# One tile and one block per step: 806 groups of one step in place of 416 groups of two in a four-layer graph kernel

## The chip, the cores and the metric

The kernel runs on one core of a Trainium2 chip, in one launch. The metric is the device time of the launch in microseconds (us); the median of three runs of the kernel before is 5292.45 us (5291.46 to 5300.0).

## What is computed

Four graph layers follow each other over 3125 nodes of 128 features and 100,000 edges sorted by their destination `dst`. Each layer normalises the nodes, gives every edge a weight (a softmax over the edges of a destination in layers 0, 1 and 3, a degree factor in layer 2), and sums the weighted rows of the source nodes into the destination. Cut to what matters here:

```python
m = h[src] * a[:, None]                                   # a row of 128 for each edge, times its weight
h_new = jax.ops.segment_sum(m, dst, num_segments=N)       # one head in layer 0
agg = jax.ops.segment_sum(attn[:, :, None] * xp[row2], col2, num_segments=n)   # three heads in layer 1
agg = jax.ops.segment_sum(h[src] * norm, dst, num_segments=N)                  # layer 2
out = jax.ops.segment_sum(p[src] * att[:, :, None], tgt, num_segments=N)       # eight heads of 16 in layer 3
```

## The kernel before

**Steps and groups.** Edges are cut into tiles of 128, nodes into NB = 25 blocks of 128. Since `dst` is sorted, a tile belongs to one block or to two neighbouring ones. A step is one tile seen by one block: its 128 source rows are gathered (one indirect DMA, issued by GpSimd), scaled by the weights, and multiplied by a one-hot matrix (edge by node of the block), which gives a sum for the block's 128 nodes. Two steps are a group (`GROUP`, L41). Both belong to the same block, and TensorE adds the second to the first in PSUM, so that VectorE adds one sum per group to the block's accumulator in SBUF. A block with an odd number of steps gets one that is empty. L50 to L52 give 415 groups as an upper bound, rounded to 832 steps.

**The plan.** Ahead of layer 0 VectorE and TensorE work out, for each group, its block, and for each step, its tile (L330 to L415). The block numbers stand in `blk_reg`, one row of integers. Steps behind the last one that is needed get the last tile number there is (L411), which is a tile of padding.

**The pass over the steps.** `row_pass(L, W)` (L709) runs once per layer; W is 133, 390, 128 and 136 columns in layers 0 to 3. Steps are worked off in bodies of 32 (`BODY`), bodies in 8 hands of 4 steps (`HAND`). There are 26 bodies: 24 in a loop of two bodies per turn (`loop`, L770), and two written out behind it, whose addresses are constants. Five engines each have a program of their own:

- GpSimd (L796) gathers the 32 rows of a body into one of two ring buffers (`gath`, and a part of `A2`, which the profile shows as A), one body ahead of the others. A hand's places are written again when the hand of two bodies before has been used (`rows_used`, and in layer 1 `dve_rows`; in layer 2 `flushed`). In layer 2 the rows of the first body are gathered in the pass, too.
- ScalarE (L882, L889) scales the rows in layers 0 and 1, and works out the weights of the next body.
- VectorE writes four one-hot matrices per hand (`hot`, L928), scales some rows (`weigh`, L1071, in layer 1; all of them, L1074, in layer 3), adds the sums of the hand to the accumulator (L1098), and does the next body's maxima and scores in stages spread over the hands. The first stage waits until all 32 rows of the next body have landed (L943, L946, L1012). It stands behind the adds of hand 1 of a body in layers 0 and 1, behind those of hand 3 in layer 3, and is not there in layer 2. Behind the one-hots of hand 0 the accumulator is rescaled (`scale_acc`, L1034).
- TensorE (L1175) multiplies four steps per hand and then signals `multiplied`. In layers 0, 1 and 3 it also turns small tiles for the stages.

**The adds.** For each group VectorE loads the block number from `blk_reg` into a register (`group_block`, L1058), waits until the add before has ended (`flushed`, L1097), and adds:

```python
b = group_block(i, h * GPH + g)
a = acc[:, bass.ds(b, 1), :].rearrange("p o w -> p (o w)")
dve.wait_ge(flushed, i * (HANDS * GPH) + h * GPH + g + 2 * HANDS * GPH)
dve.tensor_tensor(a, a, ps[:, (h % DEPTH) * GPH + g, 0:W], ALU.add).then_inc(flushed, 1)
```

**PSUM.** With `GPH` = 2 groups per hand and `DEPTH` = 2 hands in flight, sums take four of the eight banks, one bank for each group. TensorE starts hand h when the adds of hand h-2 have ended (L1163). The stages use banks 4 to 7.

**Order of the work.** It is written out by hand; within an engine it is program order, between engines semaphores.

Of the kernel before, what the change touches and what calls it, by code (L numbers as in the profile page):

```python
# [18 lines left out]
I32 = mybir.dt.int32  # L19
ALU = mybir.AluOpType  # L20
# [3 lines left out]
P = 128  # L24
# [3 lines left out]
NB = -(-N // P)  # L28
# [9 lines left out]
H3 = 8  # L38
C3 = D // H3
K2 = 8  # L40
GROUP = 2  # L41
BODY = 32
HAND = 4
DVE_STEPS = 2
# [5 lines left out]
GROUPS_NEEDED = (TILES + NB - 1 + NB * (GROUP - 1)) // GROUP  # L50
STEPS = BODY * (-(-GROUPS_NEEDED * GROUP // BODY))
GROUPS = STEPS // GROUP  # L52
NCH = 8
CH = STEPS // NCH
ACCW = H1 * D + 2 * H1
# [6 lines left out]
def build_gnn(nc, x, src, dst, edge_attr, L0_mask, L0_W, L0_attn, L1_W, L1_We, L1_as, L1_ad, L1_ae,  # L62
              L1_gb, L1_lW, L1_lb, L1_g, L1_b, L2_W, L2_b, L2_Wd, L2_bd, L3_Wp, L3_Ws, L3_as, L3_at, out):
    ctx = ExitStack()
    with ctx:
# [242 lines left out]
        last_f = A1[0:1, 3 * EC:4 * EC]  # L308
        before = A1[0:NB, 4 * EC:5 * EC]
        in_or_after = A1[0:NB, 5 * EC:5 * EC + GROUPS]  # L310
        by_step = A1[0:NB, 6 * EC:6 * EC + STEPS].rearrange("p (g i) -> p g i", i=GROUP)
        group_no = A1[:, 8 * EC:8 * EC + GROUPS]
        plan = A1[:, 9 * EC:9 * EC + 64]
        plan_i = A1[:, 9 * EC + 64:9 * EC + 128].bitcast(I32)
        step_no = A1[:, 9 * EC + 128:9 * EC + 128 + NCH]
        diff = A1[:, 9 * EC + 160:9 * EC + 160 + P]
        coef = A1[:, 9 * EC + 320:9 * EC + 322]
        tile_i = sb("tile_i", [P, NCH], I32)
        block_lo = sb("block_lo", [P, NCH])

# [11 lines left out]
        with nc.Block() as block:  # L332
# [22 lines left out]
            @block.tensor  # L355
            def _(pe):
                pe.wait_ge(plan_ready, 1)
                for q in range(2):
                    mm = pe.matmul(ps[0:NB, q, 0:EC // 2], ones[0:1, 0:NB], last_f[:, q * EC // 2:(q + 1) * EC // 2],
                                   start=True, stop=True)  # L360
                mm.then_inc(plan_done, 1)
                pe.wait_ge(plan_ready, 2)
                pe.matmul(ps[0:NB, 2, 0:1], tri[0:NB, 0:NB], plan[0:NB, 4:5], start=True, stop=True).then_inc(plan_done, 1)
                pe.wait_ge(plan_ready, 3)
                pe.matmul(ps[0:NB, 3, 0:1], diff[0:NB, 0:NB], plan[0:NB, 6:7], start=True, stop=True).then_inc(plan_done, 1)
                pe.wait_ge(plan_ready, 4)
                pe.matmul(ps[0:1, 4, 0:GROUPS], ones[0:NB, 0:1], in_or_after, start=True, stop=True)
                for c in range(NCH):
                    mm = pe.matmul(ps[0:CH, 5, 2 * c:2 * c + 2], by_step.rearrange("p g i -> p (g i)")[:, c * CH:(c + 1) * CH],
                                   coef[0:NB, :], start=True, stop=True)  # L370
                mm.then_inc(plan_done, 1)
            @block.vector
            def _(dve):
# [13 lines left out]
                    link(dve, dve.tensor_reduce(plan[0:NB, 2 + k:3 + k], before, AX.X, ALU.add))  # L387

                link(dve, dve.tensor_tensor(plan[0:NB, 5:6], plan[0:NB, 3:4], plan[0:NB, 2:3], ALU.subtract))
                link(dve, dve.tensor_scalar(plan_i[0:NB, 0:1], plan[0:NB, 5:6], 2.0, None, ALU.add))  # L390
                link(dve, dve.tensor_scalar(plan_i[0:NB, 1:2], plan_i[0:NB, 0:1], 1, None, ALU.arith_shift_right))
                dve.tensor_copy(plan[0:NB, 4:5], plan_i[0:NB, 1:2]).then_inc(plan_ready, 1)
                dve.wait_ge(plan_done, 2)
                link(dve, dve.tensor_copy(plan[0:NB, 7:8], ps[0:NB, 2, 0:1]))
# [9 lines left out]
                link(dve, dve.tensor_scalar(in_or_after, group_no[0:NB, :], plan[0:NB, 7:8], None, ALU.is_ge))  # L404
                dve.tensor_copy(by_step, in_or_after.unsqueeze(2).broadcast_to([NB, GROUPS, GROUP])).then_inc(plan_ready, 1)
                dve.wait_ge(plan_done, 4)
                dve.tensor_scalar(blk_reg[:], ps[0:1, 4, 0:GROUPS], -1.0, None, ALU.add)
                counts = ps[0:CH, 5, 0:2 * NCH].rearrange("p (c two) -> p c two", two=2)
                dve.tensor_scalar(block_lo[0:CH, :], counts[:, :, 0], float(P), -float(P), ALU.mult, ALU.add)
                link(dve, dve.tensor_tensor(plan[0:CH, 16:16 + NCH], counts[:, :, 1], step_no[0:CH, :], ALU.add))  # L410
# [298 lines left out]
        def row_pass(L, W):  # L709
# [57 lines left out]

            nmul = {0: D, 1: H1 * D, 2: 0, 3: D}[L]

            def loop(eng, body):  # L770

                with eng.Fori(0, BODIES // 2 - 1) as u:
                    for q in range(2):
                        body(u * 2 + q, q, False)
                for q in range(2):
                    body(BODIES - 2 + q, q, q == 1)

            with nc.Block() as block:
                @block.gpsimd
                def _(pool):  # L780
                    def body(i, q):
                        pool.wait_ge(idx_copied, i + 1)
                        pool.sem_inc(pool_turns, 1)
                        for h in range(HANDS):

                            if L == 2:
                                pool.wait_ge(flushed, i * (HANDS * GPH) + (h + 1) * GPH)
                            else:
                                pool.wait_ge(rows_used, i * HANDS + h + 1)
                            pool.sem_inc(pool_turns, 1)  # L790
                            if L == 1:
                                pool.wait_ge(dve_rows, i * HANDS + h + 1)
                                pool.sem_inc(pool_turns, 1)
                            for j in range(HAND):
                                s = h * HAND + j
                                pool.indirect_dma_start(ring[q][:, s, 0:width], None, table,  # L796
                                                        bass.IndirectOffsetOnAxis(ap=idx_ring[:, q, s:s + 1], axis=0)).then_inc(rows_of[q][h], 16)
# [24 lines left out]
                def _(act):  # L822
# [34 lines left out]

                    def body(i, q, last):
                        if L == 2:
                            for h in range(HANDS):  # L860
                                act.wait_ge(rows_of[q][h], (i + 2 - q) * (8 * HAND))
                                act.sem_inc(act_turns, 1)
                        else:
                            act.wait_ge(weights_ready, i + 1)
                            act.sem_inc(act_turns, 1)
# [7 lines left out]
                                 idx_step[:, min(i + 2, BODIES) * BODY:min(i + 2, BODIES) * BODY + BODY]).then_inc(idx_copied, 1)  # L873
                        if L == 2:
                            return
                        for h in range(HANDS):
                            act.wait_ge(multiplied, i * HANDS + h + 1)
                            act.sem_inc(act_turns, 1)
                            slot = (h % SLOTS) * HAND
# [22 lines left out]
                def _(dve):  # L902
# [29 lines left out]
                        return WS[:, i * BODY:(i + 1) * BODY, k0:k1] if isinstance(i, int) else WS[:, bass.ds(i * BODY, BODY), k0:k1]  # L932

                    def rows_landed(i, q):
                        for h in range(HANDS):
                            dve.wait_ge(rows_of[q][h], (i + 2 - q) * (8 * HAND))


# [138 lines left out]
                        ins.then_inc(dve_rows if L == 1 else rows_used, 1)  # L1077

                    def body(i, q, last):
                        for h in range(HANDS):  # L1080
                            ahead = h + LEAD
                            if L in (1, 3) and ahead < HANDS:
                                weigh(i, q, ahead)
# [5 lines left out]
                            for g in range(GPH):  # L1089
# [5 lines left out]
                                        dve.wait_ge(acc_scaled, (i + 1) * (2 if L == 3 else 3))  # L1095

                                dve.wait_ge(flushed, i * (HANDS * GPH) + h * GPH + g + 2 * HANDS * GPH)  # L1097
                                dve.tensor_tensor(a, a, ps[:, (h % DEPTH) * GPH + g, 0:W], ALU.add).then_inc(flushed, 1)  # L1098
                            if h in stages[L] and not last:
                                stages[L][h](i + 1, 1 - q)  # L1100

# [10 lines left out]
                def _(pe):  # L1112
# [44 lines left out]
                    stages[1] = stages[0]  # L1157

                    def body(i, q, last):
                        for h in range(HANDS):  # L1160
                            pe.wait_ge(hot_ready, i * HANDS + h + 1)

                            pe.wait_ge(flushed, i * (HANDS * GPH) + (h + 1 + 2 * HANDS - DEPTH) * GPH)  # L1163
                            if L == 2:
                                pe.wait_ge(rows_of[q][h], (i + 2 - q) * (8 * HAND))
                            else:
# [5 lines left out]
                            for j in range(HAND):  # L1172
                                s = (h % SLOTS) * HAND + j
                                rhs = ring[q][:, h * HAND + j, 0:D] if L == 2 else row_slots(s, 1)[0][1][:, 0, 0:W]
                                mm = pe.matmul(ps[:, (h % DEPTH) * GPH + j // GROUP, 0:W], hots[s], rhs,  # L1175
                                               start=(j % GROUP == 0), stop=(j % GROUP == GROUP - 1))
                            mm.then_inc(multiplied, 1)
                            if h in stages[L] and not last:
# [616 lines left out]
```

## Time and profile before

| what | value |
|---|---|
| median of three runs | 5292.45 us |
| profiled execution, first to last instruction | 5318.6 us |
| GpSimd busy | 3356.5 us, 63% |
| TensorE busy (matmul) | 2353.8 us, 44% |
| VectorE busy | 2347.4 us, 44% |
| ScalarE busy | 1195.5 us, 22% |
| pass of layer 0, first gather to last add | 404 to 1491 us |
| pass of layer 1 | 1658 to 2751 us |
| pass of layer 2 | 2862 to 3918 us |
| pass of layer 3 | 4186 to 5288 us |

The profiled execution took 5318.6 us, 26 us (0.5%) more than the median. Engines are PE (TensorE), PEld (its weight loads), DVE (VectorE), ACT (ScalarE), POOL (GpSimd) and SP (the sync engine); L1098 is line 1098 of the kernel. Instructions that load registers, count or wait are not counted as busy: their time is seen only as idle time ahead of the next instruction. One fp32 matmul of the program is two records of PE.

### The profile page before, as it was taken

Reading aid. Unit: us, or ns where it says so; the run is one execution under the profiler, and the core shown is the slowest. Engines: PE = TensorE matmul, PEld = TensorE weight load, DVE = VectorE, ACT = ScalarE, POOL = GpSimd, SP = SyncE. Lnnn points to the kernel's source line nnn. Section 1 sums busy time; section 2 is a strip of 40 time slices with the busy share of each in tenths; the row PEclk is TensorE's granted clock in tenths of the full one; section 3 lists DMA queues with packets and bytes.
Section 4 is the critical chain, followed back from the end, with each engine's and each line's share of the span. In section 5 each row is a group of like instructions: output and inputs, shape, how many; then the busy total and the mean of one; then the engine's idle time right before and its main releaser. Section 6 shows DMA issues by size and latency. Waiting matters only on the chain. (4 is left out here: it accounts for less than half of the span.)

```text
span 5318.6 us, 58477 instructions
## 1 busy us (share of the span) xinstructions
PE 2353.8 (44%) x8604; PEld 1750.6 (33%) x8604; DVE 2347.4 (44%) x8901; ACT 1195.5 (22%) x4279; POOL 3356.5 (63%) x3428
## 2 busy tenths in 40 slices
PE   0332444444422666666673444444451244344444
PEld 0232433433321333333342333333321233333333
DVE  0312333333344666666674222222255444455455
ACT  0011322322212666666660000000031000000000
POOL 0107777777625777777723777777723677777773
PEclk9985555555555888888885555555575555555555
DMA  2132222222313222222221222222221322222222
GB/s 73 45 79 54 55 55 54 55 55 54 50 49 84 55 54 55 54 55 55 55 18 37 53 53 53 53 53 53 53 28 49 83 54 53 53 53 53 53 53 37
DMA packets 146004, 284.49 MB, mean 53 GB/s; under 512 B 61199, under 2 KB 83484, under 8 KB 144873
## 3 DMA queue, kind: packets, MB, share of 16 engines
q0 software_dynamic: 112064, 234.72, 20.6%
q1 hardware_dynamic: 31817, 40.62, 2.6%
q10 hardware_dynamic: 1808, 6.40, 0.3%
q14 instruction: 294, 2.41, 0.2%
q8 instruction: 21, 0.34, 0.0%
HBM read 257.91 MB, written 24.80 MB: 53 GB/s over the span
## 5 line engine op out<-in xcount | busy, mean ns | idle before, releaser
L796 POOL DMA_INDIRECT A<-table,idx_ring x1664 | 1617.9, 972 | 533.2 <-issue 470.5
L796 POOL DMA_INDIRECT gath<-table,idx_ring x1536 | 1498.4, 976 | 468.3 <-issue 442.7
L1175 PE MATMUL ps<-weighted,onehot 128*128 128x133 f32 (+2 forms) x4160 | 1162.5, 451 | 484.7 <-DVE onehot L928 240.6
L1175 PEld LDWEIGHTS ps<-weighted,onehot 128*128 128x128 f32 x4160 | 893.5, 294 | 699.9 <-issue 434.6
L1098 DVE TENSOR_TENSOR A<-A,ps 128x133 f32 (+3 forms) x1664 | 596.0, 358 | 1193.7 <-PE ps L1175 585.8
L928 DVE TENSOR_SCALAR onehot<-iota_row,dst_step 128x128 f32<-128x128 f32 x2932 | 652.0, 292 | 89.3 <-issue 81.8
L882 ACT COPY weighted<-weights 128x20 f32<-128x20 f32 (+2 forms) x520 | 110.1, 212 | 1615.9 <-PE ps L1175 1589.3
L597 POOL DMA_INDIRECT gath<-table,idx_step x128 | 150.6, 1176 | 448.9 <-ACTq L673 202.4
L1175 PE MATMUL ps<-gath,onehot 128*128 128x128 f32 x832 | 213.2, 438 | 327.3 <-DMA gath<-table,idx_ring 274.5
L1175 PE MATMUL ps<-A,onehot 128*128 128x128 f32 x832 | 212.8, 437 | 316.0 <-DMA A<-table,idx_ring 316.0
L1175 PE MATMUL ps<-a_edge,wbuf 128*128 128x390 f32 x624 | 297.1, 624 | 83.0 <-DVE A L1098 80.2
L1175 PEld LDWEIGHTS ps<-gath,onehot 128*128 128x128 f32 x832 | 185.2, 328 | 355.1 <-issue 231.8
L1175 PEld LDWEIGHTS ps<-A,onehot 128*128 128x128 f32 x832 | 185.2, 327 | 343.7 <-issue 334.0
L889 ACT ACTIVATE weighted<-gath,weights 128x128 f32<-128x128 f32 x936 | 289.9, 388 | 0.0
L889 ACT ACTIVATE weighted<-A,weights 128x128 f32<-128x128 f32 x936 | 289.9, 388 | 0.0
L1123 PE MATMUL ps<-ident,topped 128*32 128x128 f32 x104 | 30.2, 393 | 574.0 <-DVE topped L943 391.8
L872 ACT COPY idx_ring<-idx_step 128x32 int32 (+1 forms) x104 | 22.6, 218 | 1074.0 <-DMA A<-table,idx_ring 527.0
L1123 PEld LDWEIGHTS ps<-ident,topped 128*32 128x32 f32 x104 | 10.3, 118 | 599.3 <-issue 597.8
L1307 POOL DMA_INDIRECT seeds<-A,seed_idx x50 | 48.1, 963 | 252.4 <-DVEq L1652 150.2
L1175 PEld LDWEIGHTS ps<-a_edge,wbuf 128*128 128x128 f32 x624 | 140.3, 240 | 187.8 <-issue 147.5
L1149 PE MATMUL ps<-ident,last_max 128*1 128x128 f32 x26 | 9.7, 371 | 399.5 <-DVE last_max L1014 399.5
L1149 PEld LDWEIGHTS ps<-ident,last_max 128*1 128x1 f32 x26 | 2.1, 79 | 406.6 <-issue 406.6
(322 smaller groups left out, 2765.2 us busy)
## 6 DMA issues: line engine op xcount, KB each, us to landing
A<-table,idx_ring POOLq DMA_INDIRECT x1664, 2.6
gath<-table,idx_ring POOLq DMA_INDIRECT x1536
edge_rows<-A SPq DMA_DIRECT2D x3, 3136.0 KB, 9.9
A<-seeds SPq DMA_DIRECT2D x2, 3136.0 KB, 10.9
A<-in_edge_attr_dram ACTq DMA_DIRECT2D x14, 444.5 KB
borders<-runs SPq DMA_DIRECT2D x52, 64.0 KB, 1.8
seeds<-A SPq DMA_DIRECT2D x1, 3236.0 KB
gath<-table,idx_step POOLq DMA_INDIRECT x128
```

What stands on the lines that cost most here:

```text
L597: pool.indirect_dma_start(gath[:, s, 0:tables[L].shape[1]], None, tables[L], bass.IndirectOffsetOnAxis(ap=idx_step[:, s:s + 1], axis=0)).t ...
L796: pool.indirect_dma_start(ring[q][:, s, 0:width], None, table, bass.IndirectOffsetOnAxis(ap=idx_ring[:, q, s:s + 1], axis=0)).then_inc(row ...
L872: act.copy(idx_ring[:, q, :], idx_step[:, bass.ds(i * BODY + 2 * BODY, BODY)] if not isinstance(i, int) else idx_step[:, min(i + 2, BODIES ...
L882: act_last = act.copy(part[:, :, nmul:W], weights[:, q, first:first + part.shape[1], 0:W - nmul])
L889: act_last = act.activation(row_slots(slot + j, 1)[0][1][:, 0, k * D:(k + 1) * D], ring[q][:, s, 0:D], ACT.Copy, scale=weights[:, q, s, k: ...
L928: last = dve.tensor_scalar(hots[(h % SLOTS) * HAND + j], iota_row[:], col, None, ALU.is_equal)
L1098: dve.tensor_tensor(a, a, ps[:, (h % DEPTH) * GPH + g, 0:W], ALU.add).then_inc(flushed, 1)
L1123: mm = pe.transpose(ps[0:BODY, 4, k * P:(k + 1) * P], topped[:, :, k], ident[:])
L1149: pe.transpose(ps[0:1, 4, 0:P], last_max[:, 0:1], ident[:]).then_inc(turned, 1)
L1175: mm = pe.matmul(ps[:, (h % DEPTH) * GPH + j // GROUP, 0:W], hots[s], rhs, start=(j % GROUP == 0), stop=(j % GROUP == GROUP - 1))
L1307: pool.indirect_dma_start(seeds, bass.IndirectOffsetOnAxis(ap=seed_idx[:, b:b + 1], axis=0), seed_vals[:, b, :], None).then_inc(done, 16)
```

## The change

GROUP becomes 1. A step is a group of its own: 806 steps are needed (782 tiles and 24 borders between blocks), and no block gets an empty one. The number of bodies stays 26 and the arrays keep 832 steps, but every engine works only 2 hands (8 steps) of the last body. `GPH` becomes 4, so VectorE adds four sums per hand to the accumulator, and TensorE starts and stops each product by itself. In layers 0, 2 and 3 two sums share a PSUM bank. In layer 1 a sum takes a bank, so there is one hand in flight: matmul j of a hand waits for the add of step j of the hand before.

```diff
-GROUP = 2
+GROUP = 1
...
+LAST_HANDS = -(-(GROUPS_NEEDED * GROUP - (STEPS - BODY)) // HAND)
...
-                pe.matmul(ps[0:1, 4, 0:GROUPS], ones[0:NB, 0:1], in_or_after, start=True, stop=True)
+                for k in range(2):
+                    pe.matmul(ps[0:1, 6 + k, 0:GROUPS // 2], ones[0:NB, 0:1], in_or_after[:, k * (GROUPS // 2):(k + 1) * (GROUPS // 2)], start=True, stop=True)
...
-                dve.tensor_scalar(blk_reg[:], ps[0:1, 4, 0:GROUPS], -1.0, None, ALU.add)
+                dve.tensor_scalar(blk_reg[:].rearrange("p (k g) -> p k g", k=2), ps[0:1, 6:8, 0:GROUPS // 2], -1.0, None, ALU.add)
...
+            def group_sums(h, g):
+
+                if L == 1:
+                    return ps[:, g, 0:W]
+                k = (h % DEPTH) * GPH + g
+                return ps[:, k // 2, (k % 2) * 256:(k % 2) * 256 + W]
+
+            def hands_of(i):
+
+                return LAST_HANDS if isinstance(i, int) and i == BODIES - 1 else HANDS
...
-                        for h in range(HANDS):
+                        for h in range(hands_of(i)):
...
-                                dve.tensor_tensor(a, a, ps[:, (h % DEPTH) * GPH + g, 0:W], ALU.add).then_inc(flushed, 1)
+                                dve.tensor_tensor(a, a, group_sums(h, g), ALU.add).then_inc(flushed, 1)
...
-                            pe.wait_ge(flushed, i * (HANDS * GPH) + (h + 1 + 2 * HANDS - DEPTH) * GPH)
+                            if L != 1:
+                                pe.wait_ge(flushed, i * (HANDS * GPH) + (h + 1 + 2 * HANDS - DEPTH) * GPH)
...
-                                mm = pe.matmul(ps[:, (h % DEPTH) * GPH + j // GROUP, 0:W], hots[s], rhs,
+                                if L == 1:
+                                    pe.wait_ge(flushed, i * (HANDS * GPH) + (h - 1 + 2 * HANDS) * GPH + j + 1)
+                                mm = pe.matmul(group_sums(h, j // GROUP), hots[s], rhs,
                                                start=(j % GROUP == 0), stop=(j % GROUP == GROUP - 1))
```

The loops over hands of GpSimd, ScalarE, VectorE (also in the wait for landed rows) and TensorE all take `hands_of(i)`. In the plan the places of some arrays move, and the rounding of a block's number of steps is written with GROUP.

## Rows read from the trace of the kernel before

**Rows 1.** The page's part 1: busy time, share of the span and instructions, by engine

```profile
PE 2353.8 (44%) x8604; PEld 1750.6 (33%) x8604; DVE 2347.4 (44%) x8901; ACT 1195.5 (22%) x4279; POOL 3356.5 (63%) x3428
```

**Rows 2.** Groups by line and form: gathers, steady stretches of layers 0, 1, 2, 3

```profile
L796 POOL DMA_INDIRECT A<-table,idx_ring x384 | 366.7, 955 | 117.1 <-issue 113.8 <-ACT weighted L889 3.4
...
L796 POOL DMA_INDIRECT A<-table,idx_ring x405 | 394.1, 973 | 123.5 <-issue 119.2 <-DVE a_edge L1071 2.4 <-DVE weighted L1071 0.6
...
L796 POOL DMA_INDIRECT gath<-table,idx_ring x384 | 363.7, 947 | 117.1 <-issue 100.0 <-DVE A L1098 17.1
...
L796 POOL DMA_INDIRECT A<-table,idx_ring x405 | 411.3, 1016 | 123.5 <-issue 123.2 <-DVE weighted L1074 0.3
```

**Rows 3.** VectorE's waits in layers 0 (600:1300), 1 (1800:2600), 2 (3000:3800), 3 (4350:5100)

```profile
DVE topped L943 <- DMA gath<-table,idx_ring: 135.4, 9, 15.5
DVE topped L943 <- DMA A<-table,idx_ring: 101.8, 9, 11.5
...
DVE scores L946 <- DMA gath<-table,idx_ring: 76.7, 10, 8.5
...
DVE scores L946 <- DMA A<-table,idx_ring: 43.2, 9, 6.0
...
DVE A L1098 <- PE ps L1175: 418.5, 149, 3.7
...
DVE scores L1012 <- DMA gath<-table,idx_ring: 145.6, 9, 16.4
DVE scores L1012 <- DMA A<-table,idx_ring: 118.0, 9, 13.2
```

**Rows 4.** Timeline of VectorE: second adds of a hand, loop, layers 0 and 1

```profile
819.68 0.30 DVE L1098 TENSOR_TENSOR A<-A,ps 128x133 f32 x1 [0.63 <-DVE A L1098]
...
2022.02 0.56 DVE L1098 TENSOR_TENSOR A<-A,ps 128x390 f32 x1 [0.36 <-DVE A L1098]
```

**Rows 5.** Groups by line and form: adds of layer 3, stretch 4200:5240

```profile
L1098 DVE TENSOR_TENSOR A<-A,ps 128x136 f32 x392 | 114.8, 293 | 120.8 <-DVE A L1098 110.0 <-DVE A L1039 5.7 <-PE ps L1175 0.4
```

**Rows 6.** Timeline, layer 0: second body's rows landed; last body's rows landed; its end

```profile
481.18 0.19 DVE L943 COPY topped<-A 128x32 f32<-128x32 f32 x1 [24.31 <-DMA A<-table,idx_ring]
...
1459.22 0.19 DVE L943 COPY topped<-A 128x32 f32<-128x32 f32 x1 [23.05 <-DMA A<-table,idx_ring]
...
1473.57 0.29 DVE L1098 TENSOR_TENSOR A<-A,ps 128x133 f32 x1 [0.47 <-DVE A L1098]
...
1490.42 0.29 DVE L1098 TENSOR_TENSOR A<-A,ps 128x133 f32 x1 [0.45 <-DVE A L1098]
```

**Rows 7.** Timeline, layer 1: the same places

```profile
1712.14 0.26 DVE L946 TENSOR_TENSOR scores<-A 128x96 f32<-128x96 f32 x1 [16.86 <-DMA A<-table,idx_ring]
...
2703.46 0.26 DVE L946 TENSOR_TENSOR scores<-A 128x96 f32<-128x96 f32 x1 [14.42 <-DMA A<-table,idx_ring]
...
2750.18 0.56 DVE L1098 TENSOR_TENSOR A<-A,ps 128x390 f32 x1 [0.20 <-DVE A L1098]
```

**Rows 8.** Timeline of TensorE in layer 1 at its two clocks, and windows of both

```profile
2001.72 2.80 PE L1175 MATMUL ps<-a_edge,wbuf 128*128 128x390 f32 x4
2004.32 2.80 PE L1175 MATMUL ps<-scan_tmp,wbuf 128*128 128x390 f32 x4
...
2007.23 2.89 PE L1175 MATMUL ps<-weighted,onehot 128*128 128x390 f32 x8
...
2000.00:2004.00 4.00, 2.87 (x7) 1.82 (x8) 3.29 (x12) 0.72 (x3) 3.08 (x4) 0.50 0.28 60
...
1800.00:2600.00 800.00, 545.94 (x1536) 283.21 (x1534) 516.33 (x1927) 495.11 (x1803) 609.73 (x625) 0.87 0.25 55
```

**Rows 9.** Timeline, layer 3: the same places as in layer 0

```profile
4233.82 0.42 DVE L1012 TENSOR_TENSOR scores<-A 128x256 f32<-128x256 f32 x1 [22.85 <-DMA A<-table,idx_ring]
...
5253.75 0.42 DVE L1012 TENSOR_TENSOR scores<-A 128x256 f32<-128x256 f32 x1 [23.81 <-DMA A<-table,idx_ring]
...
5287.27 0.29 DVE L1098 TENSOR_TENSOR A<-A,ps 128x136 f32 x1 [0.47 <-DVE A L1098]
```

**Rows 10.** Layer 2: last gather and last add (timeline), and the page's landing times

```profile
3904.15 0.96 POOL L796 DMA_INDIRECT A<-table,idx_ring  x1 [0.30 <-issue]
...
3917.42 0.29 DVE L1098 TENSOR_TENSOR A<-A,ps 128x128 f32 x1 [0.47 <-DVE A L1098]
...
A<-table,idx_ring POOLq DMA_INDIRECT x1664, 2.6
```

More of the change, by code:

```diff
@@ L310, in build_gnn @@
         in_or_after = A1[0:NB, 5 * EC:5 * EC + GROUPS]
[L311 to L317, printed above, removed]
+        by_step = A1[0:NB, 7 * EC:7 * EC + STEPS].rearrange("p (g i) -> p g i", i=GROUP)
+        group_no = A1[:, 9 * EC:9 * EC + GROUPS]
+        plan = A1[:, 11 * EC:11 * EC + 64]
+        plan_i = A1[:, 11 * EC + 64:11 * EC + 128].bitcast(I32)
+        step_no = A1[:, 11 * EC + 128:11 * EC + 128 + NCH]
+        diff = A1[:, 11 * EC + 160:11 * EC + 160 + P]
+        coef = A1[:, 11 * EC + 320:11 * EC + 322]
         tile_i = sb("tile_i", [P, NCH], I32)
@@ L389, in _ @@
                 link(dve, dve.tensor_tensor(plan[0:NB, 5:6], plan[0:NB, 3:4], plan[0:NB, 2:3], ALU.subtract))
-                link(dve, dve.tensor_scalar(plan_i[0:NB, 0:1], plan[0:NB, 5:6], 2.0, None, ALU.add))
-                link(dve, dve.tensor_scalar(plan_i[0:NB, 1:2], plan_i[0:NB, 0:1], 1, None, ALU.arith_shift_right))
+                link(dve, dve.tensor_scalar(plan_i[0:NB, 0:1], plan[0:NB, 5:6], float(GROUP), None, ALU.add))
+                link(dve, dve.tensor_scalar(plan_i[0:NB, 1:2], plan_i[0:NB, 0:1], GROUP - 1, None, ALU.arith_shift_right))
                 dve.tensor_copy(plan[0:NB, 4:5], plan_i[0:NB, 1:2]).then_inc(plan_ready, 1)
@@ L859, in body @@
                         if L == 2:
-                            for h in range(HANDS):
+                            for h in range(hands_of(i)):
                                 act.wait_ge(rows_of[q][h], (i + 2 - q) * (8 * HAND))
@@ L875, in body @@
                             return
-                        for h in range(HANDS):
+                        for h in range(hands_of(i)):
                             act.wait_ge(multiplied, i * HANDS + h + 1)
@@ L934, in rows_landed @@
                     def rows_landed(i, q):
-                        for h in range(HANDS):
+                        for h in range(hands_of(i)):
                             dve.wait_ge(rows_of[q][h], (i + 2 - q) * (8 * HAND))
@@ L1079, in body @@
                     def body(i, q, last):
-                        for h in range(HANDS):
+                        for h in range(hands_of(i)):
                             ahead = h + LEAD
@@ L1159, in body @@
                     def body(i, q, last):
-                        for h in range(HANDS):
+                        for h in range(hands_of(i)):
                             pe.wait_ge(hot_ready, i * HANDS + h + 1)
-                            pe.wait_ge(flushed, i * (HANDS * GPH) + (h + 1 + 2 * HANDS - DEPTH) * GPH)
+                            if L != 1:
+                                pe.wait_ge(flushed, i * (HANDS * GPH) + (h + 1 + 2 * HANDS - DEPTH) * GPH)
                             if L == 2:
```

## The prediction

> **What bounds the kernel now.** I read the busy times of the engines first, then the groups by line in a steady stretch of each pass, then VectorE's waits, then the timeline of VectorE. POOL is the busiest engine by far [rows 1]. In the steady part of each pass it issues gathers without a pause: between two there are only the 0.3 us of its own issue [rows 2]. A gather costs (366.7 + 117.1) / 384 = 1.260 us in layer 0, 1.278 in layer 1, 1.252 in layer 2 and 1.320 in layer 3, so a body of 32 takes 40.3, 40.9, 40.1 and 42.3 us. VectorE meets this pace once per body, where it waits for the next body's rows [rows 3]: (135.4 + 101.8) / 18 = 13.2 us in layer 0, (76.7 + 43.2) / 19 = 6.3 us in layer 1 and (145.6 + 118.0) / 18 = 14.6 us in layer 3. In layer 2 it waits for TensorE, which waits for rows: 418.5 us in 800 us, 21 us per body. The reader is to see that VectorE's busy share of 44% says little. Its own work, with all the gaps that nobody else causes, takes 40.3 - 13.2 = 27.1 us per body in layer 0, 34.6 in layer 1, 19.1 in layer 2 and 27.6 in layer 3. These are the numbers to which the change adds.
>
> **What an extra add costs.** VectorE gets two more adds per hand, 16 per body. The second add of a hand starts 0.63 us after the end of the first in layer 0, where an add takes 0.30 us; in layer 1 it starts 0.36 us after it, where an add takes 0.56 us [rows 4]. Both come to 0.92 or 0.93 us from end to end. So the pace is not set by the add but by what stands ahead of it: the block number's load into a register, the address, the wait. I take 0.92 us for each added one, 14.7 us per body, in all four layers. The nearest other row is layer 3's [rows 5]: (114.8 / 392) + (110.0 / 196) = 0.85 us, since half of the 392 adds are second ones. There eight instructions queued ahead of the adds sometimes hide a part of it. They can't hide the third and the fourth. Bounds: 0.85 and 0.97 us. In the two bodies written out, with constant addresses, it is 0.47 + 0.29 = 0.76 us [rows 6].
>
> **The steady bodies.** VectorE's own body becomes 27.1 + 14.7 = 41.8 us in layer 0 (POOL 40.3), 34.6 + 14.7 = 49.3 in layer 1 (POOL 40.9), 33.8 in layer 2 (POOL 40.1), 42.3 in layer 3 (POOL 42.3). VectorE becomes the bound in layer 1 by far and in layer 0 by a little, it draws level in layer 3, and in layer 2 the extra adds fit into its waits for TensorE. Where VectorE is the bound, POOL waits for free places in the ring; it is a body ahead, so its rows still land in time.
>
> **Layer 1's TensorE.** Its matmul j now waits for the add of step j. At 2.4 GHz a hand of four takes 2.89 us, and four at 1.2 GHz take 5.4 us (2001.72 to 2007.12) [rows 8]. After the last add of a hand, only the last matmul is left at the higher clock, about 1.1 us with its weight loads, and VectorE needs some 1.5 us for its two weighings and four one-hots meanwhile: hidden. At the lower clock the four run from the first add's end for 5.4 us, 1.4 us past the point at which VectorE could go on. Now one stretch of some 5 us per body runs at the lower clock, behind the wait for rows (granted clock 0.50 there, 0.87 over the pass [rows 8]). That wait goes, but gaps of several us at the rescaling stay. I charge 0.8 us per body (0 to 5, see the rivals): 50.1 us.
>
> **Sum by pass.** From "second body's rows landed" to "last body's rows landed" there are 24 bodies; VectorE then has the rest of body 24 and body 25 to do.
> - Layer 0 [rows 6]: 481.18 + 24 x 41.8 = 1484.4 in place of 1459.22, +25. From there it was 31.5 us to the end. The six hands left of body 24 took 14.6 us (to 1473.86); 12 more adds of 0.76 make 23.7, the rescaling and two hands of four adds about 9.5: 33.2, +2. Together +27.
> - Layer 1 [rows 7]: 1712.14 + 24 x 50.1 = 2914.5 in place of 2703.46, +211. The rest was 47.3 us; with 12 more adds but six hands of some 3.4 us less it becomes about 43, -4. Together +207.
> - Layer 3 [rows 9]: 4233.82 + 24 x 42.3 = 5249.0 in place of 5253.75, -5 (the last rows landed late, which goes with the steps cut off). The rest falls from 33.8 to about 29 us, -4. Together -9.
> - Layer 2 [rows 10]: 24 gathers of 1.252 us fall away at the end, -30. The last gather's issue came 13.6 us ahead of the last add's end; with a landing of 2.6 us, the four matmuls (2 us) and four adds (2.6 us) it is 7.5, -6. Together -36. This is the gain that the change would have in every pass without the adds.
> - The plan: two operations and one matmul over 832 columns in place of 416, an estimated +2.
>
> Also moved: ScalarE's and POOL's work per step is the same, and the PSUM halves cost nothing as long as TensorE writes two banks while VectorE reads two others. Sum: 27 + 207 - 9 - 36 + 2 = +191 us. Against the profiled span of 5318.6 that is about 5510; against the median of 5292.45, which is 26 us less, 5483.
>
> **Rivals.**
> - *The clock stays low in layer 1* (0.15). TensorE now works in pieces between adds, and each gap may drop it to 1.2 GHz. Then a hand costs 5.4 + 0.56 + 0.3 = 6.3 us where VectorE alone would need 4.9, and only the hands with long stages hide it: some 4.5 us more per body than the 50.1, 24 x 4.5 = +108: 5590. Against it: busy stretches already bring the clock to 2.4 GHz within a pass that waits every body. The Trainium skill says of the array's clock (TensorE: Matmul & The Clock Gate, Part 1) that it is throttled by default and that activity releases it; by that rule the denser stream at the low clock would free it again.
> - *The register work is partly hidden* (0.13). If the added adds cost 0.75 us, layer 1's body is 46.6 us (with no clock loss), and layers 0 and 3 stay with POOL: 24 x 3.5 = 84 and some 30 us less: 5370.
> - *Faster: an extra add costs only its busy time* (0.05). If VectorE's sequencer could load the numbers ahead, layer 0 and 3 would need 31.8 and 32.3 us per body, far under POOL, and end about 27 and 28 us sooner; layer 2 gains 37; layer 1 needs 34.6 + 16 x 0.56 = 43.6 us, +47. With +2, the sum is -43: 5249. It decides where the cost per add in layer 1 falls below some 0.67 us (0.56 + 43 / (24 x 16)). Against it: the same 0.92 us for short and for long adds [rows 4]. The Trainium skill (Advanced Engine Details and Errata, Engine Queue Depths) gives VectorE a queue of 8 instructions, so by that rule the loads would run ahead; but its page Vector Engine (DVE) Microarchitecture Reference (1.2) has each instruction's semaphore wait issued before it is decoded, and here such a wait stands between any two adds.
> - *Anything else*, such as more gaps while longer loop code is read (0.01 beyond the range).
>
> **How the numbers follow.** The forecast has 0.66. Its own range, with 0.85 to 0.97 us per add and 0 to 2 us of clock, is about 5410 to 5545. The range of 8 in 10 goes up to the clock's rival with a margin and down to the half-hidden one: 5380 to 5620. Faster by over 0.2% (about what a measurement of this kernel can tell from no change) is 0.05, within 0.2% 0.01, slower 0.94.
>
> **What the profile after would show.** In layer 1 VectorE's wait for rows (L946) is gone, POOL is idle behind L1071 or L889, and a body takes about 50 us; the granted clock says how much TensorE adds. In layer 0 L943 has hardly a wait, with 42 us per body; in layer 3 L1012 waits under 2 us; layer 2 ends some 36 us sooner after its start. Adds within a hand stand 0.92 us apart. The prediction is wrong if the third and fourth adds stand closer than that, if L946 still waits, or if layer 1's granted clock is near 0.5.

## The result, and the profile after

The kernel after took 5502.61 us (median of 4 runs, 5498.68 to 5512.25), the kernel before 5291.95 us (4 runs) beside it: a ratio of 1.0398, 95% interval 1.0383 to 1.0413, +211 us. The forecast was 5483 us, slower, with VectorE the new bound of layers 0 and 1.

Busy times (first the page's part 1, then the adds' row of part 5):

```profile
PE 2505.0 (46%) x8414; PEld 1727.6 (31%) x8414; DVE 2886.2 (53%) x10345; ACT 1171.8 (21%) x4175; POOL 3233.0 (59%) x3332
...
L1111 DVE TENSOR_TENSOR A<-A,ps 128x133 f32 (+3 forms) x3232 | 1159.0, 359 | 1708.6 <-DVE A L1111 1328.4
```

POOL is still the busiest engine by busy time, and yet it no longer sets the pace of layers 0 and 1: VectorE's adds (L1111, L1098 before) are busy for 1159 us and have 1709 us of idle time ahead of them, most of it behind the add before. The timeline of VectorE answers to [rows 6, 7, 9, 10]: in layers 0, 1 and 3 the second body's rows, the last body's rows, and the last add; in layer 2 the first gather and the last add. The fences below are layers 0, 1, 2 and 3 in this order. The first line of layer 2's is the kernel before's first gather there, which [rows 10] lack.

```profile
476.11 0.19 DVE L956 COPY topped<-A 128x32 f32<-128x32 f32 x1 [20.85 <-DMA A<-table,idx_ring]
...
1480.55 0.18 DVE L956 COPY topped<-A 128x32 f32<-128x32 f32 x1
...
1511.31 0.29 DVE L1111 TENSOR_TENSOR A<-A,ps 128x133 f32 x1 [0.47 <-DVE A L1111]
```

```profile
1733.46 0.26 DVE L959 TENSOR_TENSOR scores<-A 128x96 f32<-128x96 f32 x1 [11.92 <-DMA A<-table,idx_ring]
...
2945.74 0.25 DVE L959 TENSOR_TENSOR scores<-A 128x96 f32<-128x96 f32 x1
...
2986.22 0.56 DVE L1111 TENSOR_TENSOR A<-A,ps 128x390 f32 x1 [0.20 <-DVE A L1111]
```

```profile
2863.50 0.95 POOL L597 DMA_INDIRECT gath<-table,idx_step  x1 [168.75 <-SPq L778]
...
3096.89 0.94 POOL L599 DMA_INDIRECT gath<-table,idx_step  x1 [206.10 <-SPq L791]
...
4115.02 0.29 DVE L1111 TENSOR_TENSOR A<-A,ps 128x128 f32 x1 [0.47 <-DVE A L1111]
```

```profile
4431.29 0.42 DVE L1025 TENSOR_TENSOR scores<-A 128x256 f32<-128x256 f32 x1 [15.71 <-DMA A<-table,idx_ring]
...
5438.81 0.42 DVE L1025 TENSOR_TENSOR scores<-A 128x256 f32<-128x256 f32 x1
...
5465.99 0.30 DVE L1111 TENSOR_TENSOR A<-A,ps 128x136 f32 x1 [0.46 <-DVE A L1111]
```

The last body's rows now stand without a bracket in all three: VectorE found them landed. From these rows, over 24 bodies:

| pass | body, predicted | body, measured | whole pass, predicted | measured | against before_again |
|---|---|---|---|---|---|
| layer 0 | 41.8 us | 41.85 us | +27 us | +26.0 us | +27.5 us |
| layer 1 | 50.1 us | 50.5 us | +207 us | +214.7 us | +223.2 us |
| layer 2 | POOL's pace | POOL's pace | -36 us | -35.8 us | -33.3 us |
| layer 3 | 42.3 us | 41.98 us | -9 us | -18.7 us | -13.1 us |

These bodies are means over 24, and the last of them, which is written out, is shorter: 38.0 us in layer 0, 46.6 in layer 1, 37.3 in layer 3. The 23 ahead of it take 42.0, 50.7 and 42.2 us. In layer 0 they alternate between 40.4 and 43.8 us, since every second body holds the loop's turn, at which VectorE is idle for some 3.2 us.

The spans give 5496.9 - 5318.6 = +178.3 us: the passes' +186.2 and -8 between them. The medians differ by 211, because the profiled execution of before was itself 26 us above its median. A second profiled execution of the same kernel (before_again, below) took 5296.2 us. Of the 22 us between the two, 18 lie inside the passes, 8.5 of them in layer 1. Against it the passes come to +204.3 us (last column) and the spans to +200.7.

What VectorE waits for (us in total, times, longest) in layer 1, 1800:2900, 22 bodies; then two rows of POOL's waits there; then one row each of VectorE's for layers 0 (600:1400) and 3 (4600:5300):

```profile
DVE A L1111 <- DVE A L1111: 181.5, 498, 0.7
DVE A L1111 <- PE ps L1191: 35.2, 43, 1.9
DVE a_edge L1084 <- issue: 30.8, 11, 3.1
DVE A L1111 <- issue: 24.0, 61, 0.6
```

```profile
POOL A L809 <- ACT weighted L902: 50.9, 11, 4.7
POOL gath L809 <- DVE a_edge L1084: 46.7, 26, 3.5
```

```profile
DVE topped L956 <- issue: 1.9, 10, 0.2
```

```profile
DVE scores L1025 <- DMA gath<-table,idx_ring: 0.3, 1, 0.3
```

The waits for rows of [rows 3] (13, 6 and 15 us per body) are gone in all three passes. In layer 1 POOL waits for places in the ring instead, and in layer 0 too (37 us in 800 behind ScalarE's L902). In layer 3 it hardly does (3.6 us in 700): there the two engines are level. Layer 1's window (busy us of PE, PEld, DVE, ACT, POOL, then the granted clock) shows POOL at 60% busy where it was at 76% [rows 8], and the clock at 0.84:

```profile
1800.00:2900.00 1100.00, 754.78 (x1688) 311.10 (x1687) 758.11 (x2468) 559.48 (x2023) 661.64 (x691) 0.84 0.20 44
```

The adds themselves, in the timeline of VectorE: in the loop in layer 0, in a written-out body of layer 0, and in the loop in layer 1.

```profile
830.32 0.29 DVE L1111 TENSOR_TENSOR A<-A,ps 128x133 f32 x1 [0.61 <-DVE A L1111]
831.23 0.29 DVE L1111 TENSOR_TENSOR A<-A,ps 128x133 f32 x1 [0.61 <-DVE A L1111]
...
1482.18 0.29 DVE L1111 TENSOR_TENSOR A<-A,ps 128x133 f32 x1 [0.47 <-DVE A L1111]
1482.94 0.29 DVE L1111 TENSOR_TENSOR A<-A,ps 128x133 f32 x1 [0.47 <-DVE A L1111]
...
2203.61 0.56 DVE L1111 TENSOR_TENSOR A<-A,ps 128x390 f32 x1 [0.34 <-DVE A L1111]
2204.52 0.56 DVE L1111 TENSOR_TENSOR A<-A,ps 128x390 f32 x1 [0.35 <-DVE A L1111]
```

They start 0.91 us apart in the loops, a 0.29 us add as well as a 0.56 us one, and 0.76 us apart with constant addresses. What VectorE's sequencer (the part that reads its instructions, DVEq) does for a block number has rows of its own, with the shortest, median and longest time of one in ns:

```profile
L1074 DVEq FUSED_REGOPS  x3740: 46/190/210, 445.2 to 5465.6; - x197
L1074 DVEq TENSOR_LOAD <-blk_reg x3284: 296/303/566, 445.3 to 5465.3; - x194
L1074 DVEq SEQ_ASSERT  x3284: 23/23/35, 446.1 to 5465.8; - x194
```

A load (0.30 us) and the two instructions that check the number against its bounds (0.19 and 0.02 us) are 0.52 us of the 0.91.

### The profile page after: what moved, and what is told of

The parts are those of the page before. It is cut to its first block and busy times, and to the rows that moved or that the text cites. A ratio compares the mean times of both kernels' runs of the same rounds, so it can differ in the third digit from the quotient of the medians.

```text
span 5496.9 us, 69102 instructions
## 1 busy us (share of the span) xinstructions
PE 2505.0 (46%) x8414; PEld 1727.6 (31%) x8414; DVE 2886.2 (53%) x10345; ACT 1171.8 (21%) x4175; POOL 3233.0 (59%) x3332
## 5 line engine op out<-in xcount | busy, mean ns | idle before, releaser
L1111 DVE TENSOR_TENSOR A<-A,ps 128x133 f32 (+3 forms) x3232 | 1159.0, 359 | 1708.6 <-DVE A L1111 1328.4
L809 POOL DMA_INDIRECT A<-table,idx_ring x1568 | 1510.9, 964 | 612.1 <-issue 434.6
L809 POOL DMA_INDIRECT gath<-table,idx_ring x1536 | 1481.9, 965 | 607.5 <-issue 432.3
L1191 PE MATMUL ps<-weighted,onehot 128*128 128x133 f32 (+2 forms) x4048 | 1276.9, 484 | 1064.6 <-DVE A L1111 546.5
L941 DVE TENSOR_SCALAR onehot<-iota_row,dst_step 128x128 f32<-128x128 f32 x2844 | 634.0, 298 | 71.1 <-issue 66.6
L1191 PE MATMUL ps<-a_edge,wbuf 128*128 128x390 f32 x600 | 317.1, 645 | 130.6 <-DVE A L1111 130.3
L902 ACT ACTIVATE weighted<-gath,weights 128x128 f32<-128x128 f32 x936 | 289.9, 388 | 0.0
L902 ACT ACTIVATE weighted<-A,weights 128x128 f32<-128x128 f32 x892 | 276.2, 388 | 0.0
L1191 PEld LDWEIGHTS ps<-a_edge,wbuf 128*128 128x128 f32 x600 | 114.3, 225 | 282.8 <-DVE A L1111 258.4
L902 ACT ACTIVATE a_edge<-gath,weights 128x128 f32<-128x128 f32 x364 | 111.8, 388 | 0.0
L1087 DVE TENSOR_TENSOR weighted<-gath,weights 128x128 f32<-128x128 f32 x416 | 92.9, 284 | 33.3 <-issue 31.1
L1191 PE MATMUL ps<-scan_tmp,wbuf 128*128 128x390 f32 x200 | 109.5, 669 | 0.0
```

The lines of the kernel that those rows point to most:

```text
L902: act_last = act.activation(row_slots(slot + j, 1)[0][1][:, 0, k * D:(k + 1) * D], ring[q][:, s, 0:D], ACT.Copy, scale=weights[:, q, s, k: ...
L941: last = dve.tensor_scalar(hots[(h % SLOTS) * HAND + j], iota_row[:], col, None, ALU.is_equal)
L1087: ins = dve.tensor_tensor(slot[:, 0:D].rearrange("p (k c) -> p k c", c=C3), ring[q][:, s, 0:D].rearrange("p (k c) -> p k c", c=C3), weight ...
L1111: dve.tensor_tensor(a, a, group_sums(h, g), ALU.add).then_inc(flushed, 1)
L1191: mm = pe.matmul(group_sums(h, j // GROUP), hots[s], rhs, start=(j % GROUP == 0), stop=(j % GROUP == GROUP - 1))
```

## The experiments

Ratios are against the kernel before, run beside each on the same chip, with a 95% interval. Its medians were 5299.75 us beside cut_only, no_cut and loads_ahead, 5301.4 beside no_checks, ahead_no_checks, warm and one_hand, and 5288.89 beside the rest, so runs of different groups compare better by their ratios. The theory: **each add pays for the instructions of its block number** (a register load, two instructions that compare the number with its bounds, called comparisons below, address arithmetic, a wait: six between two adds, seven with the add itself), and the pass pays that where VectorE binds. Rivals: the lost time is TensorE's, from one hand in flight or from its clock; or it comes from the cut.

**before_again** is the kernel before, once more.

> The kernel before, unchanged, once more under the profiler. The profiled execution of before took 5318.6 us where its other runs took 5290 to 5300. If its surplus of 26 us belongs to that one execution, this one's span lies near 5292; if the profiler costs this kernel 26 us each time, it lies near 5318 again.

5298.1 us, span 5296.2 us. The surplus of the first profiled execution was its own, and the difference of medians is the one to explain.

**cut_only** and **no_cut** part the change in two. cut_only keeps groups of two and works 5 hands of the last body (818 steps are needed with groups of two); no_cut is the kernel after with all 8 hands.

```diff
+                return 5 if isinstance(i, int) and i == BODIES - 1 else HANDS
...
-LAST_HANDS = -(-(GROUPS_NEEDED * GROUP - (STEPS - BODY)) // HAND)
+LAST_HANDS = BODY // HAND
```

> The kernel before with groups of two, and 5 hands in place of 8 in the last body (818 steps are needed with these edges). No add is added. Theory that the cut is worth what it takes off POOL's stream and off the end of a pass: layer 2 12 gathers of 1.25 us and some 5 us of late landings, -20; layers 0 and 3 lose VectorE's last wait (13 to 15 us), the late landing (8 to 9) and three hands of 2.3 us, about -27 and -30; layer 1 -6, -7 and three hands of 3.3 us, about -22. Sum -99: 5193 us. Rival: the late landings at the end of a pass have nothing to do with the steps cut off, and stay: about -70, 5222 us.

> The changed kernel with all 8 hands in the last body, as before: the adds alone. Theory: layer 2 +36, layers 0 and 1 six hands of some 4 and 5 us each, +24 and +29, layer 3 six hands of 4.2 us and the late rows, +33. Sum +122: 5625 us. Rival, that the cut is hidden behind VectorE in layers 0, 1 and 3 and costs nothing to undo there: 5539 us.

cut_only: 5207.0 us (5203.65 to 5209.02), ratio 0.9828 (0.9811 to 0.9844). no_cut: 5639.19 us (5637.89 to 5639.86), 1.0642 (1.0624 to 1.066). So the cut is worth 92 us with 3 hands gone, and 5639 - 5503 = 137 us (129 by the ratios) with 6 gone. Groups of one alone cost 340 us; no_cut was expected at 5625 us, and its rival at 5539 is out. cut_only gained a little less than the 99 us of its theory, and more than its rival's 70. The twelve gathers that it takes out of each pass are 12 x (1.26 + 1.278 + 1.252 + 1.32) = 61 us. Beside before_again's trace, rows at the end land some 16 us sooner beyond that (last section), and what VectorE does behind the last rows of layers 0, 1 and 3 is 21 us shorter.

**one_hand** gives layer 1 of the kernel before its new order in TensorE: one hand of sums in flight, a wait for the group's add before each group.

```diff
+                return ps[:, g if L == 1 else (h % DEPTH) * GPH + g, 0:W]
...
+                            if L != 1:
+                                pe.wait_ge(flushed, i * (HANDS * GPH) + (h + 1 + 2 * HANDS - DEPTH) * GPH)
...
+                                if L == 1 and j % GROUP == 0:
+                                    pe.wait_ge(flushed, i * (HANDS * GPH) + (h - 1 + 2 * HANDS) * GPH + j // GROUP + 1)
```

> The kernel before (groups of two), but in layer 1 only one hand of sums in flight: a group's first matmul waits for the add of the same group of the hand before. No add is added. Theory, that VectorE's slack of 6.3 us per body hides this: within 0.3% of before, 5290 to 5310 us. Rival, that giving up the second hand in flight is itself a main part of what layer 1 lost: 50 us or more over before.

5315.85 us (5308.54 to 5318.73), 1.0028 (1.0016 to 1.0039): +15 us, within the 0.3% expected, though over the 5310. VectorE's waits in its layer 1 (1800:2600) show why so little:

```profile
DVE A L1102 <- PE ps L1182: 100.5, 79, 3.7
...
DVE scores L950 <- DMA gath<-table,idx_ring: 35.4, 10, 4.7
```

The coupling costs VectorE about 5 us per body at the adds, and its waits for rows shrink from 6.3 us per body to 1.8. A body still takes 41.3 us, and 12 us more are spent behind the last rows. Under POOL's pace the coupling was paid out of slack. That alone doesn't clear it in the kernel after, where there is no slack; there all waits for TensorE in layer 1 are 1.76 us per body (next section), at most 42 of the 211 us.

**loads_ahead** is the kernel after with one load of a hand's four block numbers at the hand's start. All waits stay.

```diff
+                        return nc.values_load_multi_w_load_instructions(cols, engines=[mybir.EngineType.DVE], min_val=0, max_val=NB - 1)[1]
...
+                            blocks = group_blocks(i, h)
...
-                                b = group_block(i, h * GPH + g)
+                                b = blocks[g]
```

> The changed kernel, but VectorE loads the four block numbers of a hand with one load at the hand's start, ahead of its weighings and one-hots, in place of one load ahead of each add. The waits between the adds stay. Theory, that register work between the adds sets their pace of 0.91 us: adds stand some 0.7 us apart in layer 1 and 0.5 in the others, VectorE's body falls to some 42 us in layer 1 and below POOL's in layers 0 and 3; about 5230 us (5180 to 5290). Rival, that the wait for the add before sets the pace: still 0.9 us apart, 5480 to 5510 us.

5527.75 us (5524.76 to 5532.9), 1.0435 (1.0418 to 1.0453). This was a **miss by 300 us**. VectorE's timeline in layer 1, then in layer 0:

```profile
2202.27 2.67 DVE L1117 TENSOR_TENSOR A<-A,ps 128x390 f32 x4 [0.24 <-DVE A L1069]
2206.10 0.48 DVE L1089 TENSOR_SCALAR a_edge<-gath,weights 128x128 f32<-128x128 f32 x2 [1.16 <-issue]
...
822.42 0.88 DVE L941 TENSOR_SCALAR onehot<-iota_row,dst_step 128x128 f32<-128x128 f32 x4 [1.74 <-issue]
```

The adds did close up: four in 2.67 us are 0.70 us apart, with the wait between them still there. But 1.2 to 1.7 us of idle time named "issue" now stand at the hand's start, where the load and its eight comparisons are (two per number). So the wait was not what spaced the adds, and moving the same instructions away from the adds doesn't hide them. In layer 0 it paid all the same: a body fell to 39.9 us, POOL's pace, as expected. In layer 1 it rose to 52.0 us and in layer 3 to 42.9. The Trainium skill (Advanced Engine Details and Errata, Engine Queue Depths) gives VectorE a queue of 8 instructions; from that one could expect a block of instructions ahead of short operations to be run through while the queue empties. The rows differ: the block is 0.34 us of load and 4 x (0.18 + 0.02) us of comparisons at the medians, 1.2 us in all, and 1.2 us or more of idleness stand there.

**no_checks** leaves every load in its place and drops the two comparisons behind it. **ahead_no_checks** does both.

```diff
-                        return dve.value_load(col, min_val=0, max_val=NB - 1)
+                        return nc.values_load(col, engines=[mybir.EngineType.DVE], min_val=0, max_val=NB - 1,
+                                              skip_runtime_bounds_check_because="the plan counts blocks from 0 to NB - 1")
```

> The changed kernel, with each block number's load as it is, but without the two instructions behind it that compare the number with its bounds. Seven instructions stand between two adds in the changed kernel's loops, five here; no wait is changed. Theory, that VectorE's own instruction stream (not the wait for the add before) sets the pace of 0.91 us: 0.91 x 5/7 = 0.65 us, in layer 1 the 0.70 us at which adds ran in the run with the loads ahead. Layer 1's body falls from 50.5 to some 43 us, layer 0 and 3 go back to POOL's pace: about 5270 us (5230 to 5330). Rival, that what takes the time is the load itself and not the number of instructions: 5450 us or more.

> The changed kernel with one load of four block numbers at each hand's start, and without the eight instructions that compare them with their bounds. In the run with the checks the gaps between the adds were gone (0.70 us from add to add in layer 1, 0.41 in layer 0) but 1.4 us stood at each hand's start. If the eight checks make up some 0.8 us of these, layer 1's body comes to 45 or 46 us and layers 0 and 3 are POOL's: about 5320 us. If the load itself makes the 1.4 us: within 0.5% of 5528.

no_checks: 5282.5 us (5275.42 to 5292.78), 0.9966 (0.9955 to 0.9978). ahead_no_checks: 5303.64 us (5299.68 to 5310.75), 1.0004 (0.9994 to 1.0014). The first lies in its range, the second near the 5320 us expected with eight comparisons at some 0.8 us (layer 1's body is 45.6 us). Two comparisons per load were worth 5503 - 5283 = 220 us (229 by the ratios), as much as the whole loss. VectorE's timeline of no_checks in layers 0 and 1, and its waits there (600:1400 and 1800:2650):

```profile
831.43 0.29 DVE L1112 TENSOR_TENSOR A<-A,ps 128x133 f32 x1 [0.33 <-DVE A L1112]
832.06 0.29 DVE L1112 TENSOR_TENSOR A<-A,ps 128x133 f32 x1 [0.33 <-DVE A L1112]
...
2117.11 2.67 DVE L1112 TENSOR_TENSOR A<-A,ps 128x390 f32 x4 [0.25 <-DVE A L1069]
```

```profile
DVE topped L956 <- DMA gath<-table,idx_ring: 96.5, 10, 9.7
DVE topped L956 <- DMA A<-table,idx_ring: 56.6, 10, 5.9
...
DVE A L1112 <- PE ps L1192: 33.9, 20, 2.5
```

In layer 0 the adds stand 0.63 us apart in place of 0.91, and POOL binds again: VectorE waits (96.5 + 56.6) / 20 = 7.7 us per body for rows. Its steady body takes 40.3 us, so its own part is 40.3 - 7.7 = 32.6 us, 9.4 us less than the 42.0 of the kernel after; 32 adds at 0.28 us less are 9.0 us. In layer 1 the floor is now the add's 0.56 us and its hand-over, 0.70 us in all, so a body saves 32 x 0.21 = 6.7 us by this; measured are 44.2 us in place of 50.5.

**before_no_checks** drops the comparisons from the kernel before.

> The kernel before, without the two comparisons of a loaded block number with its bounds. Theory: GpSimd's gathers bound every steady body here, and VectorE waits 13, 6 and 15 us per body for rows, so the 0.2 us that each add gets cheaper only lengthens those waits; only the tails of the passes are shorter: 5280 to 5295 us, ratio 0.997 to 1.000. Rival (VectorE's register work lies on the path in the kernel before too): 16 adds x 0.2 us x 26 bodies in three passes is 250 us, so half of it or more would show: 5170 or less.

5285.87 us (10 runs), 0.9998 (0.9989 to 1.0008), as expected. VectorE's waits for rows in layer 0 (600:1300) went from 13.2 to 17.5 us per body, (155.5 + 142.0) / 17; 16 adds at 0.28 us less would be 4.5 us of it:

```profile
DVE topped L943 <- DMA gath<-table,idx_ring: 155.5, 8, 19.6
DVE topped L943 <- DMA A<-table,idx_ring: 142.0, 9, 16.3
```

The same edit is worth 220 us in one kernel and nothing that can be told in the other.

**warm** and **no_checks_warm** add seven matmuls of 384 columns, read by nobody, behind hand 0 of each body in layer 1, to keep TensorE's clock up.

```diff
+                            if L == 1 and h == 0:
+                                for _ in range(7):
+                                    pe.matmul(ps[:, 7, 128:512], ident[:], xs[:, 0:3, :].rearrange("p b f -> p (b f)"), start=True, stop=True)
```

> The changed kernel, with seven matmuls of 384 columns that nobody reads added on TensorE behind hand 0 of each body in layer 1, where it stood idle for some 6 us during the rescaling and dropped to the lower clock. Theory, that the lower clock behind this gap costs VectorE its wait for hand 1 (1.9 us) and a part of the other waits for TensorE (38.7 us in 22 bodies): the granted clock of layer 1 rises from 0.84 to above 0.95, 25 to 40 us less, 5465 to 5480 us. Rival, that the waits come from matmul j's wait for add j at either clock: 5495 to 5510.

> The kernel after, without the two comparisons, and with seven more matmuls of 384 columns behind hand 0 of each body in layer 1, whose product nobody reads. Theory: without the comparisons layer 1's body is 44.2 us, of which VectorE still waits 1.7 us for TensorE at its lower clock; with the clock higher it comes to 42 to 43 us: 5282 - 24 x 1.5 = 5245, range 5230 to 5265, and a granted clock above 0.92. Rival (the extra matmuls cost TensorE what they give back, or the body is bound by something else): 5275 to 5295.

warm: 5480.32 us (5479.03 to 5484.09), 1.0338 (1.032 to 1.0355). The time is at the upper end of the one expected; the clock is not, 0.88 in place of over 0.95. VectorE's waits for TensorE at the adds fell from 35.2 us in 22 bodies to 12.4 in 21, but 18.5 us of waits at the weighing came, in part where its wait for "issue" at the loop's turn had been. A body takes 49.7 us in place of 50.5:

```profile
DVE a_edge L1084 <- PE ps L1191: 18.5, 7, 2.8
...
DVE A L1111 <- PE ps L1191: 12.4, 24, 1.6
DVE a_edge L1084 <- issue: 11.3, 4, 3.0
```

no_checks_warm: 5281.3 us (10 runs), 0.9985 (0.9975 to 0.9994), against 0.9966 without the matmuls: a **miss**, no gain, where 5245 was expected. Its window and VectorE's wait, 1800:2650:

```profile
1800.00:2650.00 850.00, 627.65 (x1766) 293.17 (x1764) 666.75 (x2177) 494.22 (x1787) 602.20 (x621) 0.93 0.20 51
```

```profile
DVE A L1112 <- PE ps L1192: 37.0, 37, 1.9
```

The clock was at 0.92 already and stayed at 0.93; the waits for TensorE are 37.0 us in place of 33.9, in smaller pieces. That fits the rival, that the added work costs what it gives back; it doesn't tell it from a body bound by something else.

**cut_no_checks** joins the two parts that help: groups of two, 5 last hands, no comparisons.

> Groups of two steps as before, the last body cut to 5 hands (818 steps are needed), and no comparisons. Theory: GpSimd bounds the bodies, so beside the 5207 us of the cut alone only the tails get shorter: 5198 to 5207. Rival (VectorE's cheaper adds bring the gathers forward): below 5180.

5192.74 us (5188.34 to 5197.59), ratio 0.982 (0.9804 to 0.9836), a little under the range, as before beside it was 11 us faster too. That is the best kernel of this study, 1.8% under before. Its interval overlaps with cut_only's, so the cut carries the gain and nothing beyond it is shown. What groups of one save over it (12 more steps cut) is less than what their extra adds cost in layer 1 even without the comparisons: 44.2 us per body where POOL needs 40.9. From second rows to last add, layer 1 takes 1100 us in no_checks and 1007 here.

## Why the prediction was right, and where its terms were off

- **The extra add at 0.92 us.** 0.91 measured in layers 0 and 1, 0.76 with constant addresses as taken. The view that gave it was the second add of a hand [rows 4], the same distance for short and long adds. It was right also that the time lies outside the busy times: an added add is busy for 0.29 to 0.56 us, and the rest of its 0.91 us is idle time in front of it.
- **VectorE's own body by subtraction** (POOL's pace less the wait for rows, plus 14.7 us). 41.8 and 49.3 us were worked out for layers 0 and 1; the steady bodies measured 42.0, and 50.7 - 1.76 (next point) = 48.9. In layer 3 42.3 was both POOL's pace and VectorE's sum; measured 42.2. That the means over 24 bodies also come out at 41.85 and 41.98 is in part luck: the prediction let all 24 run at the loop's pace, and the written-out one at the end takes 4 to 5 us less.
- **Layer 1's TensorE: the term was mis-sized**, 0.8 us per body against (35.2 + 3.5) / 22 = 1.76 (the 3.5 us are four waits at the weighing L1084 in the same view). The argument expected about one slow stretch per body, at the rescaling. The longest one is there, in the timeline of both engines; the fence's last line is the window ahead of another wait, the add at 2221.78 (0.45 us), with the granted clock third from the end:

```profile
2232.59 5.57 PE L1191 MATMUL ps<-weighted,onehot 128*128 128x390 f32 x8 [6.19 <-DVE A L1111]
...
2238.39 0.56 DVE L1111 TENSOR_TENSOR A<-A,ps 128x390 f32 x1 [1.89 <-PE ps L1191]
...
2239.01 3.70 PE L1191 MATMUL ps<-a_edge,wbuf 128*128 128x390 f32 x8 [0.85 <-DVE A L1111]
...
2219.50:2221.80 2.30, 2.05 (x4) 0.61 (x2) 1.66 (x11) 1.76 (x7) 1.69 (x3) 0.52 0.14 29
```

  After 6.19 us of idleness the hand of four takes 5.57 us, with VectorE 1.89 us late; the next takes 3.70. What was missed: the clock falls more often than once per body. Between 2136 and 2238 us, two bodies, it was at the lower level in eight stretches. Three of them fall in hands that TensorE began after 1.3, 1.2 and 1.5 us of waiting for an add (at 2198, 2210 and 2217 us). Of the waits for TensorE at the adds only eight are of 1.5 us or more, and in the 1.5 us ahead of the smaller ones the granted clock was 0.50 to 0.89 too. one_hand shows that the coupling exists apart from the extra adds. How the 1.76 us split into clock and coupling is not settled: warm, whose matmuls fill only the pause at the rescaling, takes away 0.8 us per body. The Trainium skill (TensorE: Matmul & The Clock Gate, Part 1) says that activity releases the clock. The windows agree as far as the rival goes: 0.84 in layer 1 with 69% of TensorE busy, 0.50 in layers 0, 2 and 3. The rival with a low clock all through (5590 us) is out.
- **Layer 2, -36 us**: -35.8. **Layer 3, -9 us**: -18.7. The last body takes 37.3 us in place of the 42.3 charged (-5 us), the 23 ahead of it 0.1 us less each (-3), and the end 27.5 us in place of 29. Before's late last rows are not the cause: the prediction had taken them out in full.
- **The half-hidden rival** (5370 us) is out: the third and fourth adds stand as far apart as the second. **The faster rival** (5249 us) fell with its premise, that an extra add costs only its busy time: the cost is 0.91 us. no_checks comes near its turning point of 0.67 us: there layer 1's adds are 0.70 us apart, and the kernel comes out 0.3% under before. That is no clean test of its sum, as there all 32 adds of a body are cheaper and not the added 16 alone.
- **The sum**: +191 forecast, +186 in the passes. How near these are owes something to the trace they were both read from, which was 22 us longer than before_again's. The passes forecast from it gave a span of 5510 us, 13 more than the 5496.9 measured; the 26 us taken off made it 5483, 20 less than the median of 5502.6. Against before_again the passes grew by 204 us, 13 more than forecast, and layer 1 by 223, 16 more: 0.8 us per body for TensorE where 1.76 were needed is 23 us, of which a shorter end took some back.

## What to carry to other kernels

Before splitting work into more and smaller operations, measure the distance between two of them in the timeline, not the busy time of one, and read which engine's slack will pay for it: here it was 0.91 us for a 0.29 us add. Look at what stands between them in the instruction stream; two instructions that compare a register with its bounds were 0.28 us of it, free while GpSimd was the bound, 220 us once VectorE was. When a change has two halves, such as fewer steps and smaller groups, run them apart: here one was worth -92 us or more and the other +340.

## What the hardware showed that was not expected

- Moving the load and the comparisons off the adds cost in the whole somewhat more than it saved: 1.2 to 1.7 us per hand at "issue", against 3 x 0.2 us saved between the adds of a hand in layer 1, 3 x 0.48 between short ones (four in 1.59 us), and the load ahead of the first. Layer 0's pass became 44 us shorter by it, layer 1's 43 and layer 3's 27 us longer.
- Landings were late at the end of a pass. The padding steps of before all gather the same tile's rows. The windows of before and of after, at the end of layer 2, show the DMA share (second number from the end) at 0.71 in place of 0.20 while fewer GB/s move (the last number):

```profile
3885.00:3915.00 30.00, 8.71 (x34) 7.68 (x35) 6.72 (x29) 0.22 (x1) 15.23 (x17) 0.50 0.71 37
```

```profile
4080.00:4115.00 35.00, 12.92 (x52) 11.03 (x50) 12.48 (x51) 0.44 (x2) 20.53 (x22) 0.50 0.20 44
```

  It goes with the padding steps, and not with the size of the groups or the end of a pass; windows at the end of layer 2 in no_cut (groups of one, padding gathered) and in cut_only (groups of two, most of the padding cut) show it:

```profile
4190.00:4215.00 25.00, 8.19 (x32) 7.13 (x32) 7.01 (x29) 0.22 (x1) 6.08 (x7) 0.50 0.75 32
```

```profile
3800.00:3820.00 20.00, 8.18 (x32) 7.12 (x32) 5.97 (x27) 0.00 (x0) 14.90 (x16) 0.50 0.24 52
```

  That the repeated address is what makes them slow is inferred from the plan, not shown by a run of its own.
- TensorE's extra matmuls raised its granted clock only from 0.84 to 0.88, and from 0.92 to 0.93 where the kernel was quicker.
